# Second cross attention: the values laid out so that one transfer carries a head of all four batch and group pairs

**Profile.** How to read it: one execution, slowest core, us unless ns; L and a number is a source line. 1 busy time by engine, 2 the same in 40 slices (tenths; PEclk the granted TensorE clock), 3 DMA queues, 4 the chain that set the end, 5 groups by cost and what they waited for, 6 DMA issues and landing times. The chain is left out here.

```text
span 1784.6 us, 28218 instructions
## 1 busy us (share of the span) xinstructions
PE 1621.7 (91%) x9620; PEld 1057.6 (59%) x9620; DVE 1136.5 (64%) x1976; ACT 1056.8 (59%) x1387; POOL 966.0 (54%) x737
## 2 busy tenths in 40 slices
PE   5889999999999999988998989996989888698799
PEld 3445545444444444378787978884544436477579
DVE  7567677777777777476775833447787855586513
ACT  4566688888888888833556433311676773354452
POOL 1466688888888888952233610202334444486405
PEclk9999999999999999999999999996999999899899
DMA  2011121111111111030000010103234321000101
GB/s 96 26 34 33 36 69 37 43 35 41 50 50 35 41 35 36 25 107 27 1 2 10 4 39 24 25 13 78 66 73 109 73 74 28 13 1 1 36 15 48
DMA packets 57109, 70.93 MB, mean 40 GB/s; under 512 B 21102, under 2 KB 44682, under 8 KB 57005
## 3 DMA queue, kind: packets, MB, share of 16 engines
q1 hardware_dynamic: 57005, 69.57, 13.9%
HBM read 41.59 MB, written 2.37 MB: 25 GB/s over the span
## 5 line engine op out<-in xcount | busy, mean ns | idle before, releaser
L1694 POOL TENSOR_TENSOR x<-x,sa_p_buf 128x1024 f32<-128x1024 f32 x190 | 453.3, 2386 | 125.6 <-ACT sa_p_buf L1430 112.9
L1562 DVE TENSOR_REDUCE sa_mx<-sa_front 128x1 f32<-128x512 f32 x512 | 327.7, 682 | 106.2 <-PE sa_front L1285 105.1
L1430 ACT ACTIVATE sa_p_buf<-sa_score 128x1024 f32<-128x1024 f32 x256 | 249.2, 1024 | 130.6 <-PE sa_score L1322 130.4
L1341 PE MATMUL sa_out<-sa_p_buf,sa_v_buf 128*64 128x512 f32 x1024 | 246.4, 602 | 0.0
L607 ACT ACTIVATE sa_p_buf<-sa_score 128x1024 f32<-128x1024 f32 (+1 forms) x160 | 140.5, 942 | 74.6 <-PE sa_score L555 74.5
L402 DVE TENSOR_REDUCE sa_mx<-sa_front 128x1 f32<-128x512 f32 (+1 forms) x224 | 136.5, 651 | 31.8 <-PE sa_front L316 28.3
L3067 POOL TENSOR_TENSOR x<-x,bias_out 128x1024 f32<-128x1024 f32 x24 | 59.6, 2498 | 172.7 <-POOLq L3395 142.0
L1341 PEld LDWEIGHTS sa_out<-sa_p_buf,sa_v_buf 128*64 128x64 f32 x1024 | 64.5, 136 | 123.5 <-issue 97.4
L1285 PE MATMUL sa_front<-sa_k_hi,sa_q_hi 64*128 64x512 f32 x512 | 117.1, 453 | 22.2 <-DVE sa_mx L1562 17.1
L1440 ACT ACTIVATE sa_score<-sa_m_all 128x1024 f32<-128x1024 f32 x128 | 130.9, 1035 | 0.4 <-DMA sa_m_all<-sa_m_line 0.4
L660 POOL TENSOR_SCALAR_AFFINE_SELECT sa_p_buf<-sa_p_buf 128x128 f32<-128x128 f32 x256 | 65.6, 293 | 119.2 <-ACT sa_p_buf L607 119.1
(11 more groups left out here) (290 smaller groups left out, 3541.2 us busy)
## 6 DMA issues: line engine op xcount, KB each, us to landing
sa_m_all<-sa_m_line SPq DMA_DIRECT2D x16, 512.0 KB, 3.6
x<-sa_m_line SPq DMA_DIRECT2D x16, 512.0 KB, 4.3
sa_v_buf<-o SPq DMA_DIRECT2D x15, 512.0 KB, 5.1
x<-in_x SPq DMA_DIRECT2D x8, 512.0 KB, 6.8
sa_q_stack<-sa_hi SPq DMA_DIRECT2D x32, 128.0 KB, 2.6
sa_k_stack<-sa_hi SPq DMA_DIRECT2D x32, 128.0 KB, 2.7
sa_recip<-sa_den_out SPq DMA_DIRECT2D x32, 128.0 KB, 2.7
ff_w<-in_L_xattn_ff_w SPq DMA_DIRECT2D x16, 128.0 KB, 2.2
```

Source lines behind the costliest of these rows:

```text
L1341: mm = pe.matmul(out_ps[64 * j:64 * j + 64, :], v_buf[:, b, kt, 64 * j:64 * j + 64], p_buf[:, s % NPB, j, :], start=(kt == 0), stop=(kt == ...
L1430: nc.scalar.activation(p_buf[:, s % NPB], score_ps[s % len(score_ps)][:], ACT.Exp, scale=SCALE).then_inc(exp_done, G)
L1562: dve.tensor_reduce(mx[:, b, j, qt, half:half + 1], front_ps[bank(item, j)][:], AX.X, ALU.max).then_inc(drained, 1)
L1694: nc.gpsimd.tensor_tensor(acc[:, h], prev, cur, ALU.add).then_inc(added, 1)
```

**Old kernel.**

| what | value |
|---|---|
| timed executions | 1782.29, 3129.28, 6248.30 us (median 3129.28) |
| profiled execution, its own time | 1786.37 us |
| its span | 1784.6 us |
| mean granted clock of TensorE | 0.972 |
| TensorE busy, weight loads busy | 91%, 59% of the span |
| VectorE, ScalarE, GpSimd busy | 64%, 59%, 54% of the span |
| the stage's first and last matmul | from 1523.25 us to about 1648.9 us |

**Computes.**

```python
D_DEC, D_ENC, H, D_MLP = (256, 192, 16, 1024)
HD = D_DEC // H                                   # 16
...
h = _layernorm(x, ln2_w, ln2_b)
q = (h @ q_w + q_b).reshape(B, T, H, HD).transpose(0, 2, 1, 3)      # B = 2, T = 1024
k = (enc @ k_w + k_b).reshape(B, S, H, HD).transpose(0, 2, 1, 3)    # S = 77
v = (enc @ v_w + v_b).reshape(B, S, H, HD).transpose(0, 2, 1, 3)
attn = jnp.einsum('bhtd,bhsd->bhts', q, k) * scale
attn = jnp.where(enc_mask[:, None, None, :], neg, attn)
attn = jax.nn.softmax(attn, axis=-1)
ca = jnp.einsum('bhts,bhsd->bhtd', attn, v).transpose(0, 2, 1, 3).reshape(B, T, C)
x = x + ca @ out_w + out_b
```

**Change tried.** The columns of the values are ordered head, element of the head, then the pair of batch and group (four pairs), in `v_sb` and in `v_blk`. A piece of a head is then one run of 16 x 4 fp32 values, 256 bytes, on each of its rows, and one transfer moves it for both batches and both groups. There are 12 transfers in place of 24, each of at most 77 runs of 256 bytes in place of at most 154 runs of 64 bytes. The semaphore count that TensorE waits for is halved. ScalarE's eviction writes its 512 values at a step of 16 bytes, once, and TensorE's weight loads from `v_blk` read 128 values per partition at a step of 16 bytes in place of adjacent ones, 160 times.

```diff
-        v_sb = sb("v_sb", [P, B, QG, HR, dh])
-        v_blk = sb("v_blk", [P, B, NBLK, QG, P])
+        v_sb = sb("v_sb", [P, HR, dh, B * QG])
+        v_blk = sb("v_blk", [P, NBLK, HR, dh, B * QG])
...
                 for h, blk, to, of in PIECES:
-                    for b in range(B):
-                        sp.dma_start(v_blk[to, b, blk, :, h * dh:(h + 1) * dh], v_sb[of, b, :, h, :]).then_inc(v_in, DMA)
+                    sp.dma_start(v_blk[to, blk, h], v_sb[of, h]).then_inc(v_in, DMA)
...
-                        pe.wait_ge(v_in, DMA * B * len(PIECES))
+                        pe.wait_ge(v_in, DMA * len(PIECES))
                     for blk in range(NBLK):
-                        mm = pe.matmul(o_ps[:, first * P:(tile(n) + 1) * P], v_blk[:, batch(n), blk, group(n), :],
+                        mm = pe.matmul(o_ps[:, first * P:(tile(n) + 1) * P], v_blk[:, blk, :, :, batch(n) * QG + group(n)].rearrange("p h d -> p (h d)"),
                                        turned[:, n // PAIR % 2, blk].rearrange("p u t -> p (u t)"),
...
-                    nc.scalar.activation(v_sb[0:TC].rearrange("p b g h d -> p (b g h d)"), o_ps[0:TC, :],
+                    nc.scalar.activation(v_sb[0:TC].rearrange("p h d c -> p c h d"),
+                                         o_ps[0:TC, :].rearrange("p (c h d) -> p c h d", h=HR, d=dh),
                                          ACT.Identity).then_inc(v_out, 1)
```

**Forecast.** TensorE was taken to set the pace, busy 95 of the 102 us behind the start of the stage. Savings of 8.0 + 2.2 - 1 = about 9 us from 1782.3 us gave 1773 us, between 1767 and 1784.

**After the run.** About level: a run takes 0.28% less time than it did.

| what | before | after |
|---|---|---|
| median of the timed executions | 1785.12 us | 1780.55 us |
| lowest | 1782.20 us | 1776.09 us |
| ratio | | 0.9972, 95% interval 0.9965 to 0.9979 |
| span of the profiled execution | 1784.6 us | 1779.4 us |
| mean granted clock | 0.972 | 0.974 |

The changed kernel is faster by 0.28%, 5.0 us, with an interval of 3.7 to 6.2 us. The forecast was 1773 us. Two executions of the kernel before, of 3129 and 6248 us, are disturbed ones and stand outside the ratio.

What follows compares the result with a forecast made beforehand.

Steps and rivals of the forecast that it cites:

- the wait is for the transfers: Start of the stage: TensorE stands still 8.01 us, to 1552.13 us, waiting for the 24 transfers into `v_blk`.
- 12 issues end it: Ahead of the first matmul with the values: twelve issues take 10.2 us, land near 1541.9 us, and save 8.0 us.
- the scattered eviction may delay the first issue by some tenths: Before the transfers: the eviction writing at a step may delay the first issue by some tenths of a us.
- the slow first group behind the pause goes with it, 2.2 us: First ten matmuls behind the pause: 4.61 us against 2.42 us later, at a lower clock; without a pause 2.2 us go.
- 1 us is given back: After the removed pause: other engines no longer finish three units ahead, the pipeline fills while TensorE runs, costing 1 us.
- the sum of 9 us: End of the stage, on the path of everything behind it: 8.0 + 2.2 - 1 = about 9 us saved, 0.5%.
- the weight loads are hidden even at twice the length: Loads from `v_blk`: 190 ns beside matmuls of 379 ns, hidden even doubled, except before the first of each group of five.
- The strongest rival: Loads at a 16-byte step: threefold slower, 570 ns; 160 matmuls wait 190 ns each, 30 us, ending near 1803 us.
- The predicted time itself: Whole kernel: 1773 us, measured against the undisturbed 1782.3 us; within 2% was given a chance of 0.93.

**Why the forecast of 9 us came out as 5: the wait went, but slower weight loads took back 3.9 us.**

The kernel got faster because its values are moved by 12 transfers in place of 24. TensorE had stood still for 8.0 us ahead of its first matmul with the values until the last transfer landed; the 24 issues took 20.44 us, the 12 take 9.42 us, and the wait is gone. It gained 5.0 us (ratio 0.9972, interval 0.9965 to 0.9979) and not about 10 because the new column order makes each of 160 weight loads read its 128 values at a step of 16 bytes: a load takes 329 ns in place of 190 ns, and a group of ten matmuls takes 2.54 us in place of 2.26 us from its start to the next work. With adjacent values read by the otherwise unchanged new kernel, the stage took 110.19 us in place of 114.12 us; with only the step put into the kernel before, it took 124.35 us in place of 120.63 us. So the step costs 3.9 or 3.7 us whether the pause is there or not. The new column order is not needed for the gain: with twelve transfers in the old order, read as adjacent values, the stage also took 110.19 us.

The prediction step by step:

- That the wait is for the transfers, and that 12 issues end it: right. It put the issues at 10.2 us, and they took 9.42 us. A kernel with twelve transfers of the old 64-byte runs took 10.26 us for its issues and ended the wait as well. An issue cost 0.79 us with runs of 256 bytes and 0.86 us with four times as many runs of 64, against 0.85 us each for the 24. That the scattered eviction may delay the first issue by some tenths was right too: the eviction took 1072 ns in place of 594 ns, and TensorE did not wait for it.
- That the slow first group behind the pause goes with it, 2.2 us: right. Without the pause, and with adjacent values, that group took 2.42 us in place of 4.61 us. The transposes behind it, 1.12 us in the kernel before, took 0.71 us, another 0.4 us that the sum left out.
- That 1 us is given back because the other engines can no longer run ahead in the pause: wrong, nothing was. With adjacent values the stage is 10.4 us shorter than before, which is 8.0 + 2.2 + 0.4 us less 0.2 us. From the first scores behind the first group of matmuls with the values to the next stage, the two kernels took 92.53 and 92.56 us, and ahead of such groups TensorE waited for ScalarE four times, 2.5 us in all, in both. What the other engines had finished in the pause had bought no time. So the sum of 9 us was 1.4 us too low for the pause, while it held nothing for the loads; the two errors partly cancelled, and without that luck the forecast would have been further off.
- That the weight loads are hidden even at twice the length: this is the step that failed. It compared the load of 190 ns with the 379 ns that a matmul's row shows. That duration is the time from start to end of one matmul, and its successors start long before it ends: ten of them take 2.42 us, and 2.26 us up to the next work, so a matmul is spaced 226 ns from the next. The room for a load was 226 ns and not 379, and 329 ns exceed it, while 196 ns at a step of 8 bytes did not (2.43 us for ten). The load does not cost its whole excess: ten loads together took 2.41 us, less than ten times 329 ns, so their rows overlap one another, and the spacing rose to 254 ns, 28 ns per matmul. Over the stage, two groups that had each waited 0.36 us for ScalarE no longer wait (two waits of 1.7 us in all are left of four of 2.5 us), so the 16 x 0.28 = 4.5 us came to 3.9 us. At the lower clock, which holds behind the pause, matmuls are spaced 0.44 us, and the ten loads there took a median of 337 ns from adjacent values and 333 ns at a step of 16 bytes; neither the loads nor the group (4.61 and 4.63 us) grew.
- The strongest rival, weight loads slowed by the step of 16 bytes, named the right mechanism with the wrong size: it let a load cost something only beyond 379 ns, put it at 570 ns and set 30 us on the 160 of them. It should have been a term of the sum. With what the runs showed, 10.6 us for the pause less 4 us for the loads gives 6.6 us for the stage, where the traces show 6.5 us.
- The predicted time itself was also set against 1782.3 us, the lowest execution then at hand; the median of the kernel before is 1785.12 us. That is 2.8 us of the 7.6 us by which 1773 us missed 1780.55 us.

Of the 1.5 us between the 6.5 us of the stage and the 5.0 us of the ratio, 1.1 us is seen in the two traces: where the feed forward begins, behind an idle time of 3.3 us, the granted clock was 0.52, against 0.66 in the kernel before, and from there to the end it took 1.38 us longer. Why the clock differed is not settled. In six profiled kernels the work behind the stage took either 132.1 to 132.2 us (the kernel before and the three whose loads take under 200 ns) or 133.3 to 133.4 us (the two with loads of 329 ns); the code there is the same in all. That may be a matter of when the level changed or follow from the loads; no run separates the two. All that lies outside the stage took about 1661 to 1665 us in these six profiles, so a microsecond or two out there in a single one shows nothing. The stage itself repeats: 110.19, 110.33 and 110.19 us in the three kernels that have twelve transfers and loads under 200 ns. The whole program gained less in them than the stage, 7.5 to 9.1 us with intervals that reach from 4.8 to 12.5 us, so part of the shortfall may have nothing to do with the step. Those intervals overlap that of the changed kernel's 5.0 us; that the loads cost 3.7 to 3.9 us rests on the stage's times, and the whole program's time confirms a loss only where the step was put into the kernel before (5.9 us slower, 3.7 to 7.9).

The Trainium skill bears on both sides. Its page "TensorE: Matmul & The Clock Gate", section "Back-to-back issue gap", says that in a stream of loads and matmuls the spacing is set by both; the trace agrees, 226 ns with loads of 190 ns and 254 ns with loads of 329 ns. Its page "SBUF — State Buffer", in the section "Door 1: The DMA port swizzle", describes lines of 16 bytes in SBUF, of which at least two accesses in a row must hit the same one for full speed. The loads agree: 190 ns for adjacent fp32 values and 196 ns at a step of 8 bytes, where two values share 16 bytes, and 329 ns at a step of 16 bytes, where none do. These are the loads at the full clock, and no run tried a step of 12 bytes or one above 16, so the lines themselves are not shown. The same passage allows a step of 4 fp32 values for free; read as a step of 16 bytes, the measurement speaks against it, and the measurement decides.

**What to carry to other kernels.**

When the issues of many small transfers hold up an engine, halve their number first, and keep the layout that the engines read again and again. Here twelve transfers of short runs, with the old adjacent values, gave a stage of 110.19 us; the column order with the longer runs gave no more, and the step that it puts between the values cost 3.9 us. This layout is moved once and read 160 times, so the reads weigh more. To see whether a weight load is hidden, compare it with the spacing of the matmuls, a group's time divided by its count, and not with the duration of one.

**What was not expected of the hardware.**

- A weight load of 128 fp32 columns took 190 ns from adjacent values, 196 ns at a step of 8 bytes and 329 ns at a step of 16 bytes: hardly any cost up to 8 bytes and then 1.7 times. At the lower clock it took 337 ns from adjacent values and 333 ns at a step of 16 bytes, so the step cost nothing there.
- ScalarE's eviction of 77 x 512 values from PSUM took 594 ns when it wrote in order and 1072 ns when it wrote at a step of 16 bytes. It runs once and lies off the path here.
- The run count of a transfer hardly shows in its issue: at most 77 runs of 256 bytes, 154 of 64 or 308 of 64 cost a median of 748, 807 and 822 ns.
